# First attention, tiles of 128 and 256 keys: one score matmul for the last 64 keys of two head pairs

## What was changed

For tiles 0 and 1, in the last 64 keys only the later 64 queries of the tile see anything. Two neighbouring head pairs (an even and an odd one, on the same keys) now share one score matmul for these 64 keys: its weights are the 64 late queries of the even pair and the 64 late queries of the odd pair, in a new tile `q_late`. The other keys keep one matmul for each pair, 64 columns shorter. To bring the even pair's late queries to the partitions in which the shared matmul leaves them, the even pair's queries are projected with the two halves of the tile exchanged; the mask has a second, turned copy; the value matmul, which took two pairs at a time, takes one pair at a time and turns the even one back. ScalarE and VectorE each copy `q_late` from PSUM once more per tile. The column order of the odd pair in PSUM is reversed in blocks of 64. The letters of all five engines, the bank digits and `WARM` (11 groups of 34 in all before, 9 groups of 33 after) are new throughout; the lists are left out here.

```diff
@@ -31,6 +31,7 @@
 GROUP = 2
 PAIRS_OF = (4, 2, 1, 1)
 PROBS, PROB_TS, V_RING = 3, 4, 6
+JOINT = (0, 1)
...
@@ -421,6 +423,18 @@
             walk("sp", {"x_t": load_t, "x": load, "b_v": v_shift, "b_shift": x_shift, "end": store})
             for k in range(2):
                 sp.wait_ge(stored[k], 16 * len(SIZE[k::2]))
+
+        def even_at(i, p):
+
+            return p // 2 * 3 * E + E if i == 0 else 0
+
+        def odd_at(i, p):
+
+            return p // 2 * 3 * E if i == 0 else 4 * E
+
+        def late_of(bank):
+
+            return bank.rearrange("p (d x n) -> p d x n", d=2, n=E)[:, :, ::3, :]
 
         def banks_of(name, *args):
             return [psum[:, k, :] for k in BANK_OF[name, args]]
@@ -506,8 +520,11 @@
                 pe.wait_ge(x_t_in[b % 2], 16 * (b // 2 + 1))
                 pe.wait_ge(wq_in[h], 16)
                 bank, = claim("a_q", b, i, h)
+                tokens = x_t[:, b % 2, i * P:(i + 1) * P]
+                turned_tokens = tokens.rearrange("p (q n) -> p q n", q=2)[:, ::-1, :]
                 for c in range(4):
-                    last = halves(bank[:, c * P:(c + 1) * P], wq[:, 4 * h + c, :], x_t[:, b % 2, i * P:(i + 1) * P])
+                    moving = turned_tokens if i in JOINT and c % 2 == 0 else tokens
+                    last = halves(bank[:, c * P:(c + 1) * P], wq[:, 4 * h + c, :], moving)
                 last.then_inc(q_done, 1)
 
             def project_k(b, i):
@@ -530,10 +547,22 @@
                 pe.wait_ge(q_dve, nth("dve", "a_q", (b, i, 1)))
                 pe.wait_ge(k_ready, nth("act", "a_k", (b, i)))
                 banks = claim("a_scores", b, i, c)
-                for p in range(np_):
+                queries = q_t[:, (NT * b + i) % 2, :, :]
+                for p in range(0, np_, 2 if i in JOINT else 1):
+                    keys = k_t[:, b % 2, (c + p) // 2, 0:K]
+                    if i not in JOINT:
+                        for h in range(2):
+                            last = mm(banks[h][:, p * K:(p + 1) * K], queries[half(h), c + p, :], keys[half(h)], start=True, stop=True)
+                        continue
+                    early = keys[:, 0:K - E]
                     for h in range(2):
-                        last = mm(banks[h][:, p * K:(p + 1) * K], q_t[half(h), (NT * b + i) % 2, c + p, :],
-                                  k_t[half(h), b % 2, (c + p) // 2, 0:K], start=True, stop=True)
+                        mm(banks[h][:, even_at(i, p):even_at(i, p) + K - E], queries[half(h), c + p, :], early[half(h)], start=True, stop=True)
+                    for h in range(2):
+                        mm(banks[h][:, even_at(i, p) + K - E:even_at(i, p) + K], q_late[half(h), i, (c + p) // 2, :], keys[half(h), K - E:K],
+                           start=True, stop=True)
+                    backward = early.rearrange("p (x n) -> p x n", n=E)[:, ::-1, :]
+                    for h in range(2):
+                        last = mm(banks[h][:, odd_at(i, p):odd_at(i, p) + K - E], queries[half(h), c + p + 1, :], backward[half(h)], start=True, stop=True)
                 last.then_inc(scored, 1)
 
             def turn(b, i, c):
@@ -564,12 +593,18 @@
                 pe.wait_ge(prob_t_dve, nth("dve", "a_turn", newest))
                 pe.wait_ge(v_ready, nth("dve", "a_v", (b, i)))
                 bank, = claim("a_value", b, i, c)
-                for p in range(0, max(np_, 2), 2):
+                for p in range(0, max(np_, 2), 1 if i in JOINT else 2):
                     for j in range(i + 1):
                         for h in range(2):
                             g = 2 * ((c + p) // 2) + h
-                            last = mm(bank[half(h), p * P:(p + 2) * P], v[:, (NT * b + j) % V_RING, g * E:(g + 1) * E],
-                                      two_pairs(k % PROB_TS, np_, i, h, p, j), start=(j == 0), stop=(j == i))
+                            values = v[:, (NT * b + j) % V_RING, g * E:(g + 1) * E]
+                            if i in JOINT:
+                                place, turned_probs = slice(p * P, (p + 1) * P), two_pairs(k % PROB_TS, np_, i, h, p - p % 2, j)[:, p % 2, :, :]
+                                if p % 2 == 0:
+                                    turned_probs = turned_probs[:, ::-1, :]
+                            else:
+                                place, turned_probs = slice(p * P, (p + 2) * P), two_pairs(k % PROB_TS, np_, i, h, p, j)
+                            last = mm(bank[half(h), place], values, turned_probs, start=(j == 0), stop=(j == i))
                 last.then_inc(valued, 1)
 
...
@@ -731,7 +766,10 @@
                 act.wait_ge(q_done, nth("pe", "a_q", (b, i, h)))
                 act.wait_ge(scored, nth("pe", "a_scores", last_unit(*tile(NT * b + i - 2))))
                 bank, = banks_of("a_q", b, i, h)
-                copy(q_t[:, (NT * b + i) % 2, 4 * h:4 * h + 4, :].rearrange("p c n -> p (c n)"), bank).then_inc(q_act, 1)
+                last = copy(q_t[:, (NT * b + i) % 2, 4 * h:4 * h + 4, :].rearrange("p c n -> p (c n)"), bank)
+                if i in JOINT:
+                    last = copy(q_late[:, i, 2 * h:2 * h + 2, :].rearrange("p d (x n) -> p d x n", n=E), late_of(bank))
+                last.then_inc(q_act, 1)
...
@@ -881,7 +919,10 @@
                 dve.wait_ge(q_done, nth("pe", "a_q", (b, i, h)))
                 dve.wait_ge(scored, nth("pe", "a_scores", last_unit(*tile(NT * b + i - 2))))
                 bank, = banks_of("a_q", b, i, h)
-                vec.tensor_copy(q_t[:, (NT * b + i) % 2, 4 * h:4 * h + 4, :].rearrange("p c n -> p (c n)"), bank).then_inc(q_dve, 1)
+                last = vec.tensor_copy(q_t[:, (NT * b + i) % 2, 4 * h:4 * h + 4, :].rearrange("p c n -> p (c n)"), bank)
+                if i in JOINT:
+                    last = vec.tensor_copy(q_late[:, i, 2 * h:2 * h + 2, :].rearrange("p d (x n) -> p d x n", n=E), late_of(bank))
+                last.then_inc(q_dve, 1)
...
@@ -895,7 +936,17 @@
                 bank = banks_of("a_scores", b, i, c)[h]
                 for p in range(np_):
                     o = h * np_ + p
-                    vec.tensor_tensor_reduce(prob[:, k % PROBS, h, p * K:(p + 1) * K], bank[:, p * K:(p + 1) * K], causal[:, S - K:S],
+                    masked, seen, mask = prob[:, k % PROBS, h, p * K:(p + 1) * K], bank[:, p * K:(p + 1) * K], causal[:, 0, S - K:S]
+                    if i in JOINT and p % 2 == 0:
+                        seen, mask = bank[:, even_at(i, p):even_at(i, p) + K], causal[:, 1, S - K:S]
+                    elif i in JOINT:
+                        masked, mask = masked.rearrange("p (x n) -> p x n", n=E), mask.rearrange("p (x n) -> p x n", n=E)
+                        if i == 0:
+                            seen = bank[:, even_at(0, p - 1) - E:even_at(0, p - 1) + K].rearrange("p (x n) -> p x n", n=E)[:, ::2, :]
+                        else:
+                            masked, mask = masked[:, ::-1, :], mask[:, ::-1, :]
+                            seen = bank[:, K - E:2 * K - E].rearrange("p (x n) -> p x n", n=E)
+                    vec.tensor_tensor_reduce(masked, seen, mask,
                                              -E ** -0.5, 3.0e38, ALU.add, ALU.min, negmax[:, k % 4, o:o + 1]).then_inc(max_ready, 1)
...
@@ -1209,6 +1260,7 @@
         rope[0, :, s, :] = np.concatenate([cos * f, cos * f], 1)
         rope[1, :, s, :] = np.concatenate([-sin * f, sin * f], 1)
     rope = rope.reshape(2, NT, P, 2, E).transpose(2, 0, 1, 3, 4)
+    causal = np.stack([causal, np.roll(causal, E, 0)], 1)
```

More of the change, by code:

```diff
@@ L107 @@
     "pe": (
[L108 to L119, removed]
@@ L120 @@
-    "act": (
[L121 to L133, removed]
@@ L134 @@
-    "dve": (
[L135 to L149, removed]
@@ L150 @@
-    "pool": (
[L151 to L157, removed]
+        "QQKQSQKSSVVVKQQKKVTSTSPPTSOQQPTTSSTShPPkqPvOTSTSTSKPhtTSTSkqPsTTSTSSQPQPKOvTStTSTSpshaqkPoTSTTSSpvQQaPPoTTTStSSsPQKO"
@@ new lines @@
+        "VQfTShnkqnVVnPPwvhTSTStqkPsQQvOPhpTTSTSShvPPakqKvOopTStTShsVkaKPoTSTtSTSsqPPTTQQkfSpSqnnPntvaOsowKhTSTSTStqkPvhpsTST"
+        "SakvQqoQPhpTTSTtaKPSSskqoPQOvtpTSfsannQonhpVVkqTtwafSsnnnvVowPPhtTSpsvqkPQQaOohTSTTSpSkvqPPKPaTShoOtpTSTSsaqVkvoKPhT"
+        "TfStSTSsnnknqQQPwPTTtSfTpSSsnnPnavOwohTTStSkqvKPhpsTSTSakqvoQQPhTpTSTtSSsqkKQQPPavOoTfptShannonsTpkVqwvaVftSTsnnPnVo"
+        "wPPhtSpsqkaQvQOoTTTShSpSqPPPkKvaOoThtpTSTSSsqVvkaKPohfTTTtSSSsqnnnkQQPPwTSTfSpTStnvaKPsnnoOwTThStSpkqvPshTSTSavkQQoq"
@@ new lines @@
+        "PhtTTSpTSSsavqKQQPPkOoptTSfsannonhpTkqVvVawtSfsPnnnVPowtpTShsaQkqvPOoQhTSTTSpSPqkPPvaOoKhTSptTSTSskKaqvVoPhTfSTtSTSs"
+        "nqnnkQQPPwTTTSftSpSsnnnvPKawOohTTStSpqkvPhsTSTShqkavQQPoTTSpTKPtSSsQqkavQPoOfptTSsannonVVhptwkaqvTSfsnnnoVPwPtThSpvk"
+        "qsPQaOQohTTSpSTSPPqkPaKvOohTTTpStSSsqaKkoVvPfhTSTTStSnnqnQkQswPPftTTSpSTSvnnnKasPwOohTSTSptkqvPhsTSTSqakvQQPohptTSTT"
+        "SSsavQQkqPPftKoOpTSsannonhpVkqvVawtTfSsnnnVowPPhtTSpsqQkOaQPvohTSTSTSpvqkPPPaOoKhpTTStSTSsVkaKqvoPhTTSftSTSsnqnnkQPQ"
@@ new lines @@
```

(80 more changed lines are left out.)

1 line of the change is left out of this document (added).

## What the kernel has to compute

```python
q = einsum('bsd,dhe->bshe', x, W_Q).reshape(8, 512, 8, 2, 64)    # b s group r e
k = einsum('bsd,dge->bsge', x, W_K); v = einsum('bsd,dge->bsge', x, W_V)
s = einsum('bqgre,bkge->bgrqk', q, k) / sqrt(64)
s = where(key after query, -1e6, s)
z = einsum('bgrqk,bkge->bqgre', softmax(s), v)
x = layernorm(x + einsum('bshe,hed->bsd', z, W_out) + b_out)
x = layernorm(x + two_windowed_layers(x))
```

## The kernel as it stood

| | before |
|---|---|
| time, median of 3 | 1151.34 us |
| profiled execution, its time and its span | 1151.44 us, 1149.6 us |
| TensorE matmuls | 1132.4 us busy, 98% |
| TensorE weight loads | 820.2 us, 71% |
| VectorE, ScalarE, GpSimd | 91%, 87%, 83% busy |
| granted TensorE clock, mean | 0.998 |
| scores of the first attention (L535), 1024 instructions | 163.5 us busy, 17.2 of them for the 256 of 128 columns, 34.2 for the 256 of 256 |
| transposes of the first attention (L548), 2560 of 64 columns | 102.2 us busy |
| ScalarE copy of 128x256 from PSUM (L761) | 370 ns |
| VectorE pass over 128x256 from PSUM (L1053, L1055) | 415 and 421 ns |

### Its profile

The page is one execution under the profiler, slowest core; times in us unless marked ns, Lnnn a source line. Parts: engine busy times, 40 slices in busy tenths (PEclk is TensorE's granted clock), DMA queues, the critical chain, the costliest instruction groups (busy, mean ns, idle before and its releaser), DMA issues.

```text
span 1149.6 us, 45236 instructions
## 1 busy us (share of the span) xinstructions
PE 1132.4 (98%) x17504; PEld 820.2 (71%) x17504; DVE 1040.9 (91%) x4019; ACT 1001.2 (87%) x3168; POOL 958.5 (83%) x950
## 2 busy tenths in 40 slices
...
DMA packets 31094, 31.85 MB, mean 28 GB/s; under 512 B 12576, under 2 KB 21408, under 8 KB 30752
## 3 DMA queue, kind: packets, MB, share of 16 engines
...
...
## 4 chain that ended last, share of the span: by engine, by line
PE 83%; DVE 6%; POOL 5%; issue 2%; ACT 2%; DMA 0%; SPq 0%; POOLq 0%; DVEq 0%; ACTq 0%
PE psum L496 39%; PE psum L535 11%; PE psum L571 11%; PE psum L548 7%; PE psum L649 5%; PE psum L680 4%; PE psum L631 2%; PE psum L664 2%; DVE prob L898 1%; POOL x_hat L1164 1%; POOL rnorm L1135 1%; PE psum L594 1%; DVE b_prob L980 1%; ACT b_prob L803 1%; POOL b_prob L1152 1%
## 5 line engine op out<-in xcount | busy, mean ns | idle before, releaser
L747 ACT ACTIVATE prob<-prob,negmax 128x512 f32<-128x512 f32 (+3 forms) x512 | 282.7, 558 | 16.1 <-DVE negmax L898 15.3
L898 DVE CUSTOM_DVE_ANT_0 prob<-psum,causal 128x512 f32<-128x512 f32 (+3 forms) x512 | 224.0, 484 | 11.5 <-PE psum L535 9.6
L1102 POOL TENSOR_SCALAR prob<-prob,rowinv 128x384 f32<-128x384 f32 (+1 forms) x256 | 161.2, 649 | 50.1 <-DVE rowinv L904 48.7
L803 ACT ACTIVATE b_prob<-b_prob,b_negmax 128x128 f32<-128x128 f32 x512 | 199.0, 395 | 0.8 <-DVE b_negmax L980 0.7
L496 PE MATMUL psum<-wqkv,h_t 128*64 128x512 f32 x768 | 190.8, 599 | 0.1
L535 PE MATMUL psum<-k_t,q_t 64*128 64x384 f32 (+3 forms) x1024 | 163.5, 443 | 0.7 <-DVE prob_t L910 0.6
L1122 POOL TENSOR_TENSOR r<-r 128x512 f32<-128x512 f32 x120 | 153.4, 1284 | 7.0 <-DVE r L938 6.9
L571 PE MATMUL psum<-prob_t,v 128*64 128x256 f32 x1280 | 153.1, 380 | 0.0
L980 DVE CUSTOM_DVE_ANT_0 b_prob<-psum,band,rnorm 128x128 f32<-128x128 f32 x512 | 145.8, 344 | 5.4 <-PE psum L649 4.9
L1152 POOL TENSOR_TENSOR b_prob<-b_prob,b_rowinv 128x1024 f32<-128x1024 f32 x61 | 116.0, 1902 | 27.7 <-DVE b_rowinv L1000 27.6
L1105 POOL TENSOR_TENSOR prob<-prob,rowinv 128x512 f32<-128x512 f32 x96 | 98.1, 1047 | 36.4 <-DVE rowinv L904 36.3
...
## 6 DMA issues: line engine op xcount, KB each, us to landing
...
x<-x SPq DMA_DIRECT2D x48, 0.2 KB
```

Of the source, the lines that this page charges most:

```text
L747: last = af(pr, pr, ACT.Exp, bias=negmax[:, k % 4, o:o + 1], scale=-1.0, accum_out=rowsum[:, k % 4, o:o + 1])
L803: last = af(pr, pr, ACT.Exp, bias=b_negmax[:, a, o:o + 1], scale=-1.0, accum_out=b_rowsum[:, a, o:o + 1])
L898: vec.tensor_tensor_reduce(prob[:, k % PROBS, h, p * K:(p + 1) * K], bank[:, p * K:(p + 1) * K], causal[:, S - K:S], -E ** -0.5, 3.0e38, A ...
L1102: last = gp.tensor_scalar(pr, pr, rowinv[:, k % 4, h:h + 1], 1.0, ALU.mult, ALU.mult)
```

## A guess before measuring

TensorE, busy 98% of the span, was taken as the bound. Terms: 6.4 us lost in tile 0, zero in tile 1, values even, 1 us net with the new lists; forecast 1157 us, range 1143 to 1164, slower 0.53.

## On the chip

New time over old: 1.0086, so slower.

The kernel became slower: 1161.03 us, median of 4 runs (1160.09 to 1163.18), against 1151.44 us, a ratio of 1.0086 with a 95% interval of 1.0068 to 1.0103: 9.6 us by the medians. The profiled execution took 1163.18 us, the slowest of the four, with a span of 1161.4 us.

A forecast was written before the change was run, and what follows sets the result against it.

The forecast's parts named there:

- the weight load of the score matmuls in tile 0: Score matmuls of 128 keys: loads as long as streaming 128 columns, so 2.7 us against 1.9 us, eight times, 6.4 us lost.
- Tile 1 (256 keys): Score matmuls of tile 1: the saved 64 columns are about eaten by the two exposed loads, zero net.
- The value matmuls: Value matmuls on TensorE, cut into twice as many of 128 columns: even, 1.74 us for 32 against 1.73 us for 16.
- The extra copies: 16 more copies on each of VectorE and ScalarE, 370 to 420 ns: about 6 us on each, mostly off the path.
- 1 us net with the new lists: Allowance of 1 us net, given after the extra copies' mostly off-path time, with the new order of work.
- the rival in which the loads hide: Score loads hide behind the other half's stream: tile 0 saves 0.3, tile 1 0.6 us, eight times; 1144 us; faster 0.35.

## Review

### Why the prediction was right in its main step and short in another

The prediction said: slower, 1157 us, between 1143 and 1164 us. Slower was right and 1161.03 us lies in the range; the loss was 9.6 us where 5.7 us was given.

- **The main cause is the weight load of the score matmuls in tile 0 (128 keys), as predicted.** From weight loads of 188 ns for scores and 139 ns for transposes of the same shape the prediction inferred that loading 128 weight columns takes as long as streaming 128 columns. So it expected no gain from streaming 64, a whole load more for each third matmul, and 56 ns an instruction. The 24 instructions of a unit (four head pairs) now hold TensorE 1.34 us, 56 ns each, where 16 instructions of 128 columns held it 0.95 us. That is 0.39 us in each of 16 units, 6.2 us, against 6.4 us in the prediction's sum; summed unit by unit it is 6.7 us. With tile 0's old arithmetic put back alone the kernel took 1154.52 us, 6.5 us less. That it is the size of the load, and not the instruction, two runs show. With 64 more columns streamed in one of the three matmuls the kernel took 1161.29 us, no more than without. With 96 weight columns in place of 128 in seven of the eight sequences it took 1155.66 us, four instructions holding 0.17 us in place of 0.22 us. The Trainium skill, in "TensorE: Matmul & The Clock Gate", section "LDWEIGHTS (loading the stationary operand)", puts a load at columns / 1.2 ns: an estimate by that rule is 107 ns for 128 columns and 80 ns for 96. The trace agrees for the scores: two loads for each row half took 0.22 and 0.17 us, about 111 and 84 ns a load. It does not for the transposes, which load 128 columns as well and pass at about 32 ns an instruction, two row halves at once; there the measurement decides.
- **Tile 1 (256 keys) was expected to come out even, the saved columns eaten by exposed loads, and it nearly did.** Its three groups take 0.38 + 0.17 + 0.38 us where the next step uses the same shape of the array, 0.93 us, against 0.92 us for the plain unit. The shared matmul itself holds only 0.17 us, since its loads run behind the 192 columns ahead of it. The loss shows at the two groups of 192 columns instead: 95 ns an instruction, where their streaming, by 108 ns for 256 columns, needs about 81.
- **The value matmuls, cut into twice as many of half the columns, were expected to stay even, and nearly did:** 141.9 us of TensorE before, 142.8 us after.
- **The extra copies were expected to add 6 us to VectorE and ScalarE, mostly off the path.** The 16 copies took 6.6 us on VectorE and 6.1 us on ScalarE, and the busy time of the two rose by 5.9 and 4.6 us. With tile 1's copies, values and joint scores together the kernel was 0.9 us above the new order of work alone, within the noise of both.
- **The step that missed is "1 us net with the new lists", the order of work laid anew.** The new order alone, with none of the new arithmetic, took 1153.58 us against 1151.63 us, about 2 us (ratio 1.0017, 1.0007 to 1.0027). Most of this goes with TensorE's clock, which the prediction had not priced: at a mean granted clock of 0.999 that kernel took 1151.06 to 1152.43 us, at 0.997 it took 1153.92 to 1155.16 us. Its profile shows a wait of 3.3 us for the second sequence's tokens and a mean granted clock of 0.57 in the 4 us behind it, where before it was 1.00. Yet with these tokens loaded earlier the changed kernel took 1162.09 us, the wait had turned into one of 1.98 us for VectorE, and the clock fell elsewhere. What in the order lets the clock fall is not settled.
- **A second cost was not in the sum: a wait for a copy.** In the five traces with the joint matmul in tile 0, TensorE waits 0.70 to 1.84 us, some 660 us into the kernel, for a copy into `vb_mid` that lands 3.9 to 5.0 us after its issue. Without that matmul the same wait is 0.23 us or none. Why the copy lands later is not shown.
- **The number lay below its own sum.** 6.4 and 1 us on 1151.3 us make 1158.7 us; that the forecast of 1157 us was pulled towards the rival in which the loads hide, worked out at 1144 us, is likely, but not written there. That rival did not happen, and its gain in tile 0 does not follow from its own figure: 48 instructions at 40 ns take 1.92 us, no less than the 1.9 us before. A range that held 1144 us as well as the sum says little by holding the result.
- **The parts.** From kernel to kernel the medians give 2.0 us for the order, 0.9 us for tile 1 and 6.5 us for tile 0; as successive differences they must make up nearly the 9.6 us. At like clocks they shift: two executions of the changed kernel at 0.999 took 1160.09 and 1160.25 us, 8.7 us over before. In the traces the scores of tile 0 make 6.7 of these, the wait for the copy 0.7 to 1.8.
